# Two sequences through coupling, latent attention and an MLP on each core: x first in the load queue, latent products in 64-row pairs, other step orders, and constant bf16 products at twelve places of TensorE's order

## The chip, the cores and the metric

The kernel runs on the 8 cores of one Trainium2 chip. Each core has its own two sequences and all the weights; the cores exchange nothing. The time is device microseconds of the slowest core, the median of several executions. Engines are TensorE (PE, with its weight loads as PEld), VectorE (DVE), ScalarE (ACT), GpSimd (POOL) and SyncE (SP), which issues most DMAs.

## The reference

x is 16 sequences of 512 tokens with 256 features. Six stages follow each other, called A to F below:

```python
x = x + 0.5 * _L0_ffn_ref(_layernorm(x), ...)    # A: coupling, 3 cycles
x = x + _L0_attn_ref(_layernorm(x), ...)         # B: latent attention, rope, causal
x = x + 0.5 * _L0_ffn_ref(_layernorm(x), ...)    # C: as A
x = x + 0.5 * _L1_ffn_ref(_layernorm(x), ...)    # D
x = x + _L1_attn_ref(_layernorm(x), ...)         # E: strided attention, then E2: MLP
x = x + 0.5 * _L1_ffn_ref(_layernorm(x), ...)    # F: as D
```

The parts that the change touches:

```python
# coupling (A, C)
gf = _global_net(x.mean(axis=1, keepdims=True), gc_w1, ..., gc_b3)
for _ in range(3):
    tf = _coupling_net(out, cn_w1, ..., cn_b4)      # four layers: h1, h2, h3, tf
    coupling = 0.1 + adaptive_range * (0.7 * gf + 0.3 * tf - 0.5) * 2.0
    out = out + coupling * _twist(out)
# latent attention (B), 16 heads, causal
kv_c = x @ W_kv                                     # 64 wide
kv_c = kv_c * rsqrt(mean(kv_c * kv_c) + EPS) * g_kv
q_c = x @ W_q                                       # 128 wide
k_content, v = heads(kv_c @ W_kdec), heads(kv_c @ W_vdec)
q_content = heads(q_c @ W_qdec)
k_rope, q_rope = heads(x @ W_krope), heads(q_c @ W_qrope)
```

## The kernel before

Every piece of work is a step with a name, such as `1:content.B.0.k`: sequence 1, content product of stage B, group 0 of four heads, keys. Steps of the coupling stages carry cycle and half: `0:h1.A.2.1` is the first layer of sequence 0 in stage A, cycle 2, half 1 of the tokens. Four tables, `ORDER_PE`, `ORDER_DVE`, `ORDER_ACT` and `ORDER_POOL`, say in which order each engine does its steps for both sequences. Nothing is decided at run time: an engine does its table from front to back and waits, at each step, on the semaphores that this step needs. In TensorE's table each step has its PSUM bank behind an @, and `take` makes TensorE wait until whoever read the bank's last content is through.

A step on TensorE is a few products into one to four banks. ScalarE or DVE reads the banks out. h1 (L636) is four f32 products of 128x256, h2, h3 and tf (L650 to L663) are two, one and one. An f32 product stands as two records in the profile, so h1 has eight records of 256 columns. ScalarE turns tf into the coupling, and DVE's `mix` (L950) applies it to the transposed x; cycle k of h1 waits for the mix of cycle k - 1. `max` (L730) makes coarse scores for the rows' maxima, which DVE reduces (L1023), `shift` brings the maxima back, `exp` (L756) makes the scores again for ScalarE's exponential (L1326).

Weights come in two ways. ScalarE's queue issues the three parts of `first`, the weights of stage A. SP's queue issues the two halves of sequence 0's x, then those of sequence 1 and 28 loads of everything else, the last of them w_down. DVE's `prepare` waits for all three parts of `first` and derives seven constants (L1120 to L1127). `prepare_rest` waits for all the 28 loads (`dve.wait_ge(loaded, ALL_LOADS)`) and makes the other constants (L1135 to L1158); attention B can't begin before it.

The latent kv of sequence q is scaled by DVE (`latent_scaled`, L980) into 64 of 128 columns of `LTZ`, turned by TensorE (`kvt`) and copied to `KVT`, whose rows 0 to 63 are used. `content.B.g.k` is one product of all 128 rows, the lower half of `w_kdec` being zero; `values` uses rows 0 to 63.

At the end, stage F of each half (transposition xt.F, inner, eight relus on ScalarE that DVE weights and sums, mout) is added to X by DVE (L1086), and SP stores the four halves in the order sequence 0, half 0 and 1, then sequence 1:

```python
for q in range(N):
    for h in range(HALVES):
        read_out(sp, "mout", "F", q, h)
```

Of the kernel before, what the change touches and what calls it, by code (L numbers as in the profile page):

```python
# [49 lines left out]
0:h2.A.1.0@2 0:h2.A.1.1@0 1:back.A.0@2 0:h3.A.1.0@1 0:h3.A.1.1@0 0:tf.A.1.0@1 0:tf.A.1.1@0 1:xt.B.1@0 0:h1.A.2.0@0  # L50
1:xt.B.0@1 0:h1.A.2.1@2 1:rope.B.3.k@3 1:kv.B@2 1:ql.B@3 1:rope.B.0.k@2 1:rope.B.3.q@3 1:content.B.2.q@0 1:kvt.B@1
1:rope.B.2.q@2 1:content.B.3.q@4 1:v.B@6 1:content.B.0.q@5 1:content.B.3.k@0 1:content.B.2.k@1 1:rope.B.2.k@2
1:max.B.3.0@4 0:h2.A.2.1@0 1:content.B.0.k@3 1:rope.B.0.q@0 0:h2.A.2.0@2 1:max.B.3.1@4 0:h3.A.2.0@2 0:h3.A.2.1@3
0:tf.A.2.0@1 0:tf.A.2.1@2 1:max.B.3.2@4 1:shift.B.3@0 1:max.B.0.0@4 0:back.A.1@1 1:exp.B.3.0@4 1:exp.B.3.1@0
1:exp.B.3.2@4 1:max.B.0.1@0 1:max.B.0.2@4 1:rope.B.1.k@0 1:content.B.1.q@1 1:shift.B.0@2 1:content.B.1.k@3
1:max.B.2.0@4 1:sum.B.3.0@0 1:sum.B.3.1 1:sum.B.3.2 1:rope.B.1.q@1 1:exp.B.0.0@4 1:divide.B.3@0 0:xt.B.1@2
0:back.A.0@1 1:max.B.2.1@4 1:exp.B.0.1@0 1:exp.B.0.2@4 1:sum.B.0.0@0 0:xt.B.0@1 1:sum.B.0.1 1:max.B.2.2@4
1:sum.B.0.2 0:rope.B.0.k@1 0:ql.B@0 1:shift.B.2@1 1:max.B.1.0@4 0:rope.B.0.q@0 1:divide.B.0@1 0:kv.B@2 1:max.B.1.1@4
0:content.B.0.q@1 1:max.B.1.2@4 1:exp.B.2.0@0 1:shift.B.1@4 0:kvt.B@5 1:exp.B.1.0@0 1:exp.B.1.1@4 1:sum.B.2.0@0
# [5 lines left out]
1:tf.C.0.1@3 1:tf.C.0.0@2 0:shift.B.3@0 0:exp.B.0.0@4 0:exp.B.0.1@0 0:exp.B.0.2@4 1:h1.C.1.0@0 0:content.B.2.q@1
0:content.B.2.k@2 0:rope.B.2.k@3 1:h2.C.1.0@0 0:rope.B.2.q@1 1:h3.C.1.0@0 1:h1.C.1.1@3 1:tf.C.1.0@0 0:max.B.1.0@4
1:h2.C.1.1@1 0:sum.B.0.0@0 0:sum.B.0.1 1:h3.C.1.1@1 0:max.B.1.1@4 1:tf.C.1.1@1 0:sum.B.0.2 1:h1.C.2.0@2
0:divide.B.0@3 0:max.B.1.2@4 1:h2.C.2.0@2 1:h1.C.2.1@3 0:shift.B.1@2 0:max.B.2.0@4 1:h2.C.2.1@3 1:h3.C.2.0@2
1:h3.C.2.1@3 1:tf.C.2.0@2 0:max.B.2.1@4 0:max.B.2.2@0 0:exp.B.1.0@4 0:shift.B.2@0 1:tf.C.2.1@1 1:back.C.0@2
0:exp.B.2.0@4 0:exp.B.2.1@0 0:sum.B.1.0@4 1:xt.D.0@5 0:exp.B.2.2@0 1:inner.D.0@5 0:sum.B.2.0@6 0:exp.B.1.1@0  # L70
1:back.C.1@7 0:sum.B.2.1 0:sum.B.2.2 0:exp.B.1.2@0 0:divide.B.2@6 0:sum.B.1.1 1:xt.D.1@5 0:exp.B.3.0@0 1:inner.D.1@5
0:sum.B.1.2 1:mout.D.0@6 0:exp.B.3.1@0 0:sum.B.3.0@6 0:divide.B.1@4 0:exp.B.3.2@0 0:sum.B.3.1 1:mout.D.1@7
1:xt.E.0@4 0:sum.B.3.2 0:divide.B.3@0 0:att.B.1@0 0:att.B.0@1 1:xt.E.1@2 0:proj.B.1@0 0:proj.B.0@1 1:content.E.0.k@0
1:content.E.0.q@1 0:xt.C.1@2 1:content.E.3.k@3 0:xt.C.0@4 1:content.E.2.q@5 0:h1.C.0.1@2 0:gc.C.0@3 0:h1.C.0.0@0
# [5 lines left out]
1:exp.E.0.1@0 0:back.C.0@4 0:xt.D.1@5 1:max.E.3.0@0 0:inner.D.1@4 1:shift.E.3@5 0:xt.D.0@6 1:sum.E.0.0@7  # L80
0:inner.D.0@5 1:sum.E.0.1 1:exp.E.0.2@0 1:sum.E.1.0@6 1:exp.E.0.3@2 0:mout.D.1@4 1:exp.E.1.1@2 1:sum.E.0.2
1:sum.E.0.3 1:max.E.2.0@0 0:xt.E.1@7 1:divide.E.0@4 0:mout.D.0@5 1:sum.E.1.1 1:shift.E.2@7 1:exp.E.3.0@0
1:divide.E.1@5 1:sum.E.3.0@5 0:xt.E.0@4 1:exp.E.2.0@0 1:divide.E.3@5 0:content.E.0.k@4 0:content.E.1.q@5
0:content.E.3.k@6 0:content.E.1.k@7 0:content.E.2.q@4 0:content.E.3.q@5 0:max.E.1.0@0 0:content.E.2.k@4
# [5 lines left out]
0:sum.E.0.1 0:sum.E.0.2 0:exp.E.0.3@0 1:up.0.2@2 0:sum.E.0.3 1:up.0.0@3 0:divide.E.0@2 1:down.1@0 0:att.E.0@1  # L90
0:att.E.1@2 1:up.0.1@3 0:proj.E.1@2 0:proj.E.0@3 1:down.0@0 1:xt.F.1@1 0:xt.E2.1@2 0:xt.E2.0@3 1:inner.F.1@1
0:up.1.3@0 0:up.0.1@2 0:up.0.0@0 0:up.0.3@2 1:xt.F.0@0 0:up.1.1@1 1:inner.F.0@0 1:mout.F.1@2 0:up.0.2@1 0:up.1.2@3
0:up.1.0@4 0:down.0@2 1:mout.F.0@3 0:down.1@0 0:xt.F.0@1 0:inner.F.0@1 0:xt.F.1@0 0:inner.F.1@0 0:mout.F.0@1
0:mout.F.1@0
"""
# [1519 lines left out]
```

## Time and profile before

| what | value |
|---|---|
| median of 3 runs | 501.94 us (501.85 to 502.07) |
| the profiled execution | 503.31 us |
| its span on the slowest core, core 1 | 501.4 us |
| spans of the eight cores | 493.6 to 501.4 us |
| mean granted TensorE clock, core by core | 0.931 to 0.947 |
| PE busy | 429.8 us (86%) |
| DVE busy | 315.2 us (63%) |
| ACT busy | 266.8 us (53%) |
| POOL busy | 130.7 us (26%) |

The span runs from the first to the last instruction of the kernel on one core; the execution's time holds some us around it. Busy shares are means over six stages that differ. The granted clock is 1 for TensorE's full 2.4 GHz and 0.5 for 1.2 GHz. In rows of the trace, times are us from the span's start, and what stands behind "<-" in brackets is whose work ended the engine's idle time.

### The profile page before, as it was taken

What the parts mean: (1) busy time and instruction counts of PE and PEld (TensorE: products, weight loads), DVE (VectorE), ACT (ScalarE), POOL (GpSimd) and SP (SyncE); (2) the same over time, 40 slices, a digit from 0 to 9 for tenths busy, and PEclk for the clock granted to TensorE, in tenths of its full rate; (3) what the DMA queues carried; (4) which work ended last, traced back from release to release, by engine and by line L of the source; (5) the groups of instructions that cost most, each with busy time, mean ns of one, the idle gap of its engine ahead of it and who ended that gap; (6) DMA issues with size and microseconds to landing.
All of it is one profiled execution on the core that took longest, in us unless ns stands there. A gap on an engine that the chain in (4) does not pass through costs nothing.

```text
span 501.4 us, 8833 instructions; the slowest of 8 cores (493.6 to 501.4 us)
## 1 busy us (share of the span) xinstructions
PE 429.8 (86%) x3376; PEld 293.3 (58%) x3376; DVE 315.2 (63%) x690; ACT 266.8 (53%) x477; POOL 130.7 (26%) x141
## 2 busy tenths in 40 slices
PE   0998899879887999799797899968899899998953
PEld 0876664564455467657554676743464466887831
DVE  4325958978483597468767337689664730588384
ACT  1567635634324654854685175589654555157032
POOL 2820116423332460130343400011400130171040
PEclk9999999869798999899998699999997899999975
DMA  7780000000000000000000000000000000000002
...
DMA packets 8408, 9.70 MB, mean 19 GB/s; under 512 B 2160, under 2 KB 6832, under 8 KB 8368
## 3 DMA queue, kind: packets, MB, share of 16 engines
...
HBM read 8.10 MB, written 1.05 MB: 18 GB/s over the span
## 4 chain that ended last, share of the span: by engine, by line
PE 65%; DVE 18%; ACT 9%; issue 4%; DMA 2%; POOL 1%; SPq 0%; DVEq 0%; ACTq 0%
PE ps L587 58%; DVE MX L1023 4%; PE ps L616 4%; ACT PR L1326 4%; PE ps L602 3%; DVE other L1074 2%; DMA X<-in_L_attn_x 2%; DVE stats L938 1%; POOL rstd L1424 1%; DVE X L1113 1%; ACT other L1356 1%; DVE XN L946 1%; DVE SCRATCH L990 1%; DVE mv L928 1%; ACT other L1259 1%
## 5 line engine op out<-in xcount | busy, mean ns | idle before, releaser
L587 PE MATMUL ps<-QK 32*128 32x512 f32 (+6 forms) x1128 | 75.1, 371 | 16.1 <-DVE MX L1023 7.0
L1326 ACT ACTIVATE PR<-ps 128x1536 f32<-128x1536 f32 (+4 forms) x44 | 63.0, 1453 | 34.0 <-PE ps L587 33.9
L1424 POOL TENSOR_TENSOR rstd<-var,neg_half 128x2 f32<-128x2 f32 (+1 forms) x34 | 26.4, 777 | 200.2 <-DVE var L931 198.8
L587 PEld LDWEIGHTS ps<-QK 32*128 32x128 f32 (+1 forms) x1128 | 48.6, 202 | 48.5 <-issue 24.1
L1023 DVE TENSOR_REDUCE MX<-ps 128x4 f32<-128x2048 f32 (+3 forms) x32 | 46.8, 1485 | 15.8 <-PE ps L587 15.8
L587 PE MATMUL ps<-XT,first 128*128 128x256 f32 x192 | 48.9, 405 | 4.1 <-ACT other L1255 1.6
L587 PEld LDWEIGHTS ps<-XT,first 128*128 128x128 f32 x192 | 37.7, 202 | 12.4 <-issue 4.1
L587 PE MATMUL ps<-other,first 128*128 128x256 f32 x144 | 39.5, 394 | 2.5 <-ACT other L1245 1.5
L1031 DVE TENSOR_REDUCE MX<-ps 128x2 f32<-128x1024 f32 (+6 forms) x32 | 27.5, 903 | 20.4 <-PE ps L587 20.4
L616 PE MATMUL ps<-ident,XN 128*128 128x128 f32 x112 | 20.4, 321 | 20.9 <-DVE XN L946 19.0
L1461 POOL TENSOR_SCALAR_AFFINE_SELECT PR<-PR 128x512 f32<-128x512 f32 (+1 forms) x24 | 19.8, 827 | 64.8 <-ACT PR L1326 64.7
L1356 ACT ACTIVATE other<-ps,columns 128x256 f32<-128x256 f32 x64 | 31.3, 581 | 4.9 <-PE ps L587 4.9
L1239 ACT ACTIVATE other<-ps,first 128x256 f32<-128x256 f32 x48 | 20.1, 471 | 24.5 <-PE ps L587 24.5
L1446 POOL TENSOR_TENSOR SCRATCH<-SCRATCH 128x512 f32<-128x512 f32 x16 | 20.3, 1271 | 45.9 <-DVE SCRATCH L993 45.9
L616 PEld LDWEIGHTS ps<-ident,XN 128*128 128x128 f32 x112 | 15.3, 166 | 29.0 <-DVE XN L946 24.7
L1074 DVE SCALAR_TENSOR_TENSOR other<-other,columns 128x256 f32<-128x256 f32 x56 | 30.7, 548 | 1.7
L587 PEld LDWEIGHTS ps<-other,first 128*128 128x128 f32 x144 | 25.0, 189 | 10.1 <-ACT other L1245 4.4
L587 PE MATMUL ps<-XT,w_up 128*128 128x256 f32 x128 | 29.7, 382 | 0.0
L587 PE MATMUL ps<-w_down,other 128*128 128x256 f32 x128 | 28.3, 379 | 0.0
L587 PEld LDWEIGHTS ps<-XT,w_up 128*128 128x128 f32 x128 | 23.6, 190 | 4.8 <-issue 1.8
L587 PEld LDWEIGHTS ps<-w_down,other 128*128 128x128 f32 x128 | 24.2, 190 | 3.3
L955 DVE TENSOR_TENSOR other<-other,XT 128x256 f32<-128x256 f32 x24 | 10.0, 418 | 24.8 <-ACT other L1259 24.7
...
## 6 DMA issues: line engine op xcount, KB each, us to landing
X<-in_L_attn_x SPq DMA_DIRECT2D x4, 256.0 KB, 7.7
w_up<-in_L_attn_W SPq DMA_DIRECT2D x1, 1024.0 KB, 11.6
w_down<-in_L_attn_W SPq DMA_DIRECT2D x1, 1024.0 KB, 14.0
out<-X SPq DMA_DIRECT2D x4, 256.0 KB, 2.4
...
```

Of the source, the lines that this page charges most:

```text
L587: return pe.matmul(dst, lhsT, rhs, start=start, stop=stop, skip_group_check=True)
L602: last = pe.transpose(dst[:, t * P:(t + 1) * P], src(t), ident[:])
L616: last = pe.transpose(dst[:, f * HALF + t * P:f * HALF + (t + 1) * P], src[:, t, f * P:(f + 1) * P], ident[:])
L1023: last = dve.tensor_reduce(MX[:, q, t, MAX_ROW::ROWS], ps[:, b:b + 4, first[0]:first[0] + nk[0]], AX_X, ALU.max)
L1031: last = dve.tensor_reduce(MX[:, q, t0:t0 + len(parts), at], src.rearrange("p j (t k) -> p t j k", k=nk), AX_X, ALU.max)
L1074: last = dve.scalar_tensor_tensor(g, u[:, j, :], c_mw2[:, j:j + 1], g, ALU.mult, ALU.add)
L1239: last = act.activation(H1[:, q, h, m, :], src[:, m * HALF:(m + 1) * HALF], ACT.Gelu, bias=c_b1[:, m:m + 1])
L1326: last = act.activation(PR[0:m, own, first:first + heads, lo:T], ps[0:m, b + first:b + first + heads, 0:T - lo], ACT.Exp, scale=SCALE[s])
L1356: last = act.activation(U[:, q, h, j, :], src, ACT.Relu, scale=c_mw1[:, j:j + 1], bias=c_mb1[:, j:j + 1])
L1424: pool.tensor_tensor(rstd[:, q, own], var[:, q, own], neg_half[:, own], ALU.pow).then_inc(rstd_ready.sem, 1)
L1446: pool.tensor_tensor(a, a, b, ALU.add).then_inc(rope_sum.sem, 1)
L1461: pool.affine_select(out=p, in_=p, compare_op=ALU.is_ge, fill=0.0, base=0, pattern=[[0, 4], [0, n], [1, P]], channel_multiplier=-1).then_i ...
```

## The change

Five things change.

1. In the first block SP issues everything: sequence 0's x, then the two parts of `first` that the h layers use, then the part for the global net (`GC_PART`), which has a semaphore of its own, `loaded_gc`. Before, ScalarE's queue issued the parts of `first`. In the DVE table `prepare` now stands behind the normalisation of sequence 0.
2. `KVT` now holds the latent kv twice, in rows 0 to 63 and 64 to 127, as do `w_kdec` and `w_vdec`, each loaded twice. `content.B.g.k` is two products of 64 rows and 256 tokens, one on each half of the rows, into two banks; `values` alternates between the halves. DVE and ScalarE read content.B.g.k out of the two banks.
3. A new step `warm` does n products of the constants `mask_rows` and `ident_rows` (128 rows, bf16, 224 columns) into a bank that nobody reads: twelve steps with 118 products.
4. All four tables have a new order, and TensorE's has new banks.
5. `prepare_rest` now stands in DVE's table behind the mixes of cycle 0 of both sequences, before the mixes of cycle 1; before, it stood behind the mixes of cycles 0 and 1 of sequence 1.

```diff
-        w_vdec = sb("w_vdec", [64, 256])
+        w_vdec = sb("w_vdec", [P, 256])
...
-        FIRST_PARTS = ((0, 0, 832), (896, 832, 320), (1280, 1152, ins["first"].shape[1] - 1152))
+        FIRST_PARTS, GC_PART = ((0, 0, 832), (1280, 1152, ins["first"].shape[1] - 1152)), (896, 832, 320)
...
-            loads.append((w_kdec[:], ins["W_kdec_heads"]))
+            for a in (0, 64):
+                loads.append((w_kdec[a:a + 64], ins["W_kdec_heads"][0:64]))
...
-            loads.append((w_vdec[:], ins["L0_attn_W_vdec"]))
+            for a in (0, 64):
+                loads.append((w_vdec[a:a + 64], ins["L0_attn_W_vdec"]))
...
             def _(sp):
                 for h in range(HALVES):
                     load_x(sp, 0, h)
-
-            @block.scalar
-            def _(act):
                 for to, at, n in FIRST_PARTS:
-                    act.dma_start(first[:, to:to + n], ins["first"][:, at:at + n]).then_inc(loaded_first, 16)
+                    sp.dma_start(first[:, to:to + n], ins["first"][:, at:at + n]).then_inc(loaded_first, 16)
+                to, at, n = GC_PART
+                sp.dma_start(first[:, to:to + n], ins["first"][:, at:at + n]).then_inc(loaded_gc, 16)
...
+                def kept_warm(bank, n):
+
+                    if last_job[bank] is not None:
+                        pe.wait_ge(free[last_job[bank][0]], last_job[bank][1])
+                    for _ in range(n):
+                        mm(ps[:, bank, 0:2 * P - ROWS], mask_rows[:], ident_rows[:])
...
-                        product(key, [(w_kdec[:, own], KVT[:, q, :])])
+                        b = bank_of(*key)
+                        dst = take(b, *key, width=2)
+                        for a in range(2):
+                            rows = slice(64 * a, 64 * a + 64)
+                            last = mm(dst[:, a, 0:HALF], w_kdec[rows, own], KVT[rows, q, tokens(a)])
+                        last.then_inc(full[b], 1)
...
-                        for t in range(TT):
-                            last = mm(dst[:, t // 2, (t % 2) * C:(t % 2 + 1) * C], KVT[0:64, q, t * P:(t + 1) * P],
-                                      w_vdec[:])
+                        for t in (0, 2, 1, 3):
+                            rows = slice(32 * (t - t % 2), 32 * (t - t % 2) + 64)
+                            last = mm(dst[:, t // 2, (t % 2) * C:(t % 2 + 1) * C], KVT[rows, q, t * P:(t + 1) * P],
+                                      w_vdec[rows])
...
+                    if n == first_context:
+                        pe.wait_ge(loaded_gc, 16)
...
-                        last = dve.tensor_scalar(LTZ[:, q, t, 0:64], LT[:, q, 64 * t:64 * t + 64],
+                        own = LT[:, q, 64 * t:64 * t + 64].unsqueeze(1).broadcast_to([P, 2, 64])
+                        last = dve.tensor_scalar(LTZ[:, q, t, :].rearrange("p (a n) -> p a n", a=2), own,
                                                  rstd[:, q, t:t + 1], None, ALU.mult)
```

Of the tables, one line of DVE's before and one of it now:

```diff
-1:mix.A.0.1 1:mix.A.0.0 1:mix.A.1.1 1:mix.A.1.0 0:prepare_rest.B 0:mix.A.0.0 0:mix.A.0.1 1:mix.A.2.1 1:mix.A.2.0
+1:mix.A.0.1 1:mix.A.0.0 0:mix.A.0.0 0:mix.A.0.1 0:prepare_rest.B 1:mix.A.1.1 1:mix.A.1.0 0:mix.A.1.0 1:mix.A.2.1
```

What DVE does at the start, before (stats and variance of x, the seven constants of `prepare`, the normalisation into XN):

```order
L938 BN_STATS stats<-X 128x6 x2
L928 BN_AGGR mv<-stats 128x2 x2
L931 TENSOR_SCALAR var<-mv 128x2
L1120 TENSOR_SCALAR cn_w<-cn_w,first 64x128
L1121 TENSOR_SCALAR gc_w<-gc_w,first 64x128
L1122 TENSOR_SCALAR derived<-first 128x1
L1123 TENSOR_SCALAR derived<-first 128x1
L1125 TENSOR_SCALAR derived<-derived,first 128x1
L1126 TENSOR_SCALAR derived<-derived,first 128x1
L1127 TENSOR_SCALAR derived<-derived 128x1
L946 TENSOR_SCALAR XN<-X,mv,rstd 128x256 x4
```

And the same place of the changed kernel, whose line numbers are some 20 higher:

```order
L958 BN_STATS stats<-X 128x6 x2
L948 BN_AGGR mv<-stats 128x2 x2
L951 TENSOR_SCALAR var<-mv 128x2
L966 TENSOR_SCALAR XN<-X,mv,rstd 128x256 x4
L1145 TENSOR_SCALAR cn_w<-cn_w,first 64x128
L1146 TENSOR_SCALAR gc_w<-gc_w,first 64x128
```

The normalisation has moved ahead of `prepare`.

TensorE's last steps, before: products with w_down, mout (m_out), transpositions of XN (L616), inner (m_in).

```order
L587 MATMUL ps<-w_down,other 128x256 x16
L587 MATMUL ps<-m_out,other 128x256 x2
L587 MATMUL ps<-w_down,other 128x256 x16
L616 MATMUL ps<-ident,XN 128x128 x4
L587 MATMUL ps<-XT,m_in 128x256 x2
L616 MATMUL ps<-ident,XN 128x128 x4
L587 MATMUL ps<-XT,m_in 128x256 x2
L587 MATMUL ps<-m_out,other 128x256 x4
```

And now:

```order
L589 MATMUL ps<-w_down,other 128x256 x32
L589 MATMUL ps<-m_out,other 128x256 x2
L625 MATMUL ps<-ident,XN 128x128 x4
L589 MATMUL ps<-m_out,other 128x256 x2
L589 MATMUL ps<-XT,m_in 128x256 x2
L589 MATMUL ps<-ident_rows,mask_rows 128x224 x24
L625 MATMUL ps<-ident,XN 128x128 x4
L589 MATMUL ps<-ident_rows,mask_rows 128x224 x7
L589 MATMUL ps<-XT,m_in 128x256 x2
L589 MATMUL ps<-m_out,other 128x256 x2
L589 MATMUL ps<-ident_rows,mask_rows 128x224 x24
L589 MATMUL ps<-m_out,other 128x256 x2
```

Both w_down steps stand together, both mouts of sequence 1 behind them, and 24, 7 and 24 constant products before the last transposition, inner and mout.

## Rows read from the trace of the kernel before

**Rows 1.** The page: busy time by engine, and the granted clock in 40 slices.

```profile
PE 429.8 (86%) x3376; PEld 293.3 (58%) x3376; DVE 315.2 (63%) x690; ACT 266.8 (53%) x477; POOL 130.7 (26%) x141
PEclk9999999869798999899998699999997899999975
```

**Rows 2.** The cores: span, and mean granted clock.

```profile
core 1: 501.4 us, clock 0.931
core 2: 493.6 us, clock 0.947
```

**Rows 3.** Waits of TensorE: for whom, us in total, times, longest us.

```profile
PE ps L616 <- DVE XN L946: 19.0, 4, 12.3
PE ps L587 <- ACT PR L1326: 12.6, 12, 2.4
PE ps L587 <- DVE MX L1023: 7.0, 5, 2.2
```

**Rows 4.** Busy us by stretch (a:b, length, engines' busy us, clock, DMA share, GB/s).

```profile
12.28:66.27 53.99, 48.34 (x225) 39.22 (x226) 28.82 (x89) 34.44 (x88) 14.51 (x22) 1.00 0.37 109
66.27:160.00 93.73, 79.64 (x840) 49.58 (x843) 67.30 (x113) 40.88 (x57) 34.81 (x32) 0.87 0.01 1
```

**Rows 5.** The same columns: eight low stretches' sum, then two projections apart.

```profile
sum 68.10, PE 55.37 PEld 36.52 DVE 35.51 ACT 27.34 POOL 16.40; mean PE 6.92 PEld 4.57 DVE 4.44 ACT 3.42 POOL 2.05
...
281.80:285.10 3.30, 3.30 (x10) 2.65 (x9) 0.00 (x0) 0.66 (x2) 2.49 (x2) 0.52 0.00 0
285.10:286.83 1.73, 1.73 (x10) 1.52 (x9) 1.46 (x4) 0.00 (x0) 0.00 (x0) 1.00 0.00 0
```

**Rows 6.** Timeline of the start: start us, busy us, engine, line, what, idle before.

```profile
7.82 0.75 DVE L938 BATCH_NORM_STATS2 stats<-X 128x6 f32<-128x256 f32 x2 [5.54 <-DMA X<-in_L_attn_x]
...
11.49 1.38 DVE L946 TENSOR_SCALAR XN<-X,mv,rstd 128x256 f32<-128x256 f32 x4
...
14.42 3.75 PE L587 MATMUL ps<-XT,first 128*128 128x256 f32 x8 [0.17 <-ACT XT L1216]
```

**Rows 7.** Stretch from 3 to 4 us, columns as in the fourth group.

```profile
3.00:4.00 1.00, 0.00 (x0) 0.00 (x0) 0.00 (x0) 1.00 (x1) 0.00 (x0) 1.00 1.05 227
```

**Rows 8.** The page's DMA issues: KB each, median us from issue to landing.

```profile
w_down<-in_L_attn_W SPq DMA_DIRECT2D x1, 1024.0 KB, 14.0
```

**Rows 9.** Timeline: the last load, and DVE's mixes and `prepare_rest`.

```profile
24.13 0.67 SPq L1516 DMA_DIRECT2D w_down<-in_L_attn_W  x1
...
42.59 0.42 DVE L955 TENSOR_TENSOR other<-other,XT 128x256 f32<-128x256 f32 x1 [7.66 <-ACT other L1259]
...
43.97 2.21 PE L587 MATMUL ps<-XT,first 128*128 128x256 f32 x9 [1.62 <-ACT other L1255]
...
45.52 0.21 DVE L1135 TENSOR_REDUCE derived<-ident 128x1 f32<-128x64 f32 x1
...
50.07 0.91 DVE L1158 MEMSET MX<- 128x1024 f32 x1 [0.16 <-issue]
```

**Rows 10.** Timeline of TensorE: two content.B.k steps, then one values step.

```profile
162.80 1.98 PE L587 MATMUL ps<-other,w_kdec 128*128 128x512 f32 x4
...
184.46 1.99 PE L587 MATMUL ps<-w_vdec,other 64*128 64x256 f32 x8
```

**Rows 11.** Stretch from 90 to 100 us, columns as in the fourth group.

```profile
90.00:100.00 10.00, 7.65 (x114) 5.01 (x113) 9.95 (x15) 6.51 (x12) 3.98 (x4) 0.86 0.00 0
```

**Rows 12.** Timeline of the tail.

```profile
485.58 1.11 PE L616 MATMUL ps<-ident,XN 128*128 128x128 f32 x4 [4.65 <-DVE XN L946]
...
487.47 2.05 PE L587 MATMUL ps<-XT,m_in 128*128 128x256 f32 x4 [0.78 <-ACT XT L1210]
...
494.34 2.07 PE L587 MATMUL ps<-m_out,other 128*128 128x256 f32 x4 [2.81 <-DVE other L1074]
...
496.55 0.69 DVE L1086 TENSOR_TENSOR X<-ps,X 128x512 f32<-128x512 f32 x1 [1.54 <-PE ps L587]
```

**Rows 13.** The page's DMA issues: the four stores.

```profile
out<-X SPq DMA_DIRECT2D x4, 256.0 KB, 2.4
```

More of the change, by code:

```diff
@@ L50 @@
[L50 to L59, printed above, removed]
@@ L65 @@
[L65 to L74, printed above, removed]
@@ L80 @@
[L80 to L84, printed above, removed]
@@ L90 @@
[L90 to L94, printed above, removed]
+0:xt.A.0@0 0:xt.A.1@1 0:h1.A.0.0@0 0:h1.A.0.1@1 1:xt.A.1@2 0:gc.A.0@3 1:xt.A.0@0 1:h1.A.0.1@1 0:gc.A.1@0 1:gc.A.0@2
@@ new lines @@
+0:sum.B.1.1 1:back.C.1@4 1:xt.D.0@6 0:exp.B.2.1@0 1:inner.D.0@4 0:sum.B.2.0@6 1:xt.D.1@7 0:exp.B.2.2@0 1:inner.D.1@7
+0:sum.B.2.1 0:exp.B.3.0@0 0:sum.B.2.2 1:mout.D.0@4 0:exp.B.3.1@0 0:sum.B.3.0@4 0:divide.B.2@6 0:exp.B.3.2@0
+0:sum.B.3.1 1:mout.D.1@7 0:exp.B.1.2@0 0:sum.B.3.2 1:xt.E.0@6 0:warm.W.4.7@7 0:divide.B.3@7 1:xt.E.1@0 0:sum.B.1.2
+1:content.E.2.k@6 1:content.E.0.q@7 0:divide.B.1@0 1:content.E.3.q@1 0:att.B.0@0 0:att.B.1@2 1:content.E.0.k@3
+0:proj.B.1@0 0:proj.B.0@1 1:max.E.0.0@4 1:v.E@0 1:content.E.1.q@1 0:xt.C.1@0 1:max.E.0.1@2 1:content.E.3.k@6
@@ new lines @@
+0:warm.W.6.11@7 1:exp.E.1.0@1 1:sum.E.2.0@0 1:exp.E.1.1@6 0:back.C.0@5 1:exp.E.0.0@1 0:xt.D.1@6 1:sum.E.1.0@5
+0:inner.D.1@0 1:divide.E.2@6 1:sum.E.1.1 0:xt.D.0@7 1:max.E.3.0@1 1:divide.E.1@5 1:sum.E.0.0@6 0:inner.D.0@7
+1:shift.E.3@1 1:exp.E.0.1@2 1:exp.E.0.2@0 0:mout.D.1@2 1:sum.E.0.1 1:sum.E.0.2 1:exp.E.3.0@0 1:exp.E.0.3@4
+0:mout.D.0@7 1:sum.E.3.0@0 0:warm.W.7.12@3 1:divide.E.3@7 1:sum.E.0.3 0:xt.E.1@0 0:xt.E.0@7 1:divide.E.0@1
+0:warm.W.8.3@6 0:content.E.1.k@0 1:att.E.0@1 0:content.E.3.q@2 0:content.E.1.q@0 0:v.E@1 0:max.E.1.0@3
@@ L127 @@
-0:normal.F.1 0:relu.F.0.1 0:relu.F.0.2 0:relu.F.0.3 0:relu.F.1.0 0:relu.F.1.1 0:relu.F.1.2 0:relu.F.1.3 0:mout.F.0
-0:mout.F.1
+0:stats.A.0 0:stats.A.1 0:normal.A.0 0:normal.A.1 0:prepare.A 1:stats.A.0 1:stats.A.1 1:normal.A.0 1:normal.A.1
+1:mix.A.0.1 1:mix.A.0.0 0:mix.A.0.0 0:mix.A.0.1 0:prepare_rest.B 1:mix.A.1.1 1:mix.A.1.0 0:mix.A.1.0 1:mix.A.2.1
+0:mix.A.1.1 1:back.A.1 1:mix.A.2.0 1:stats.B.1 1:back.A.0 1:stats.B.0 1:normal.B.1 1:normal.B.0 0:mix.A.2.0
+0:mix.A.2.1 0:back.A.0 0:stats.B.0 1:latent.B 1:rope.B.0.k 1:kvt.B 1:rope.B.2.k 1:rope.B.2.q 1:content.B.2.q
@@ new lines @@
+0:mix.C.1.0 1:shift.E.2 1:max.E.1.0 1:max.E.1.1 0:mix.C.2.1 1:shift.E.1 0:back.C.1 0:stats.D.1 0:mix.C.2.0
+0:normal.D.1 0:back.C.0 0:stats.D.0 0:normal.D.0 1:divide.E.2 0:relu.D.1.0 1:max.E.3.0 0:relu.D.1.1 1:divide.E.1
+1:shift.E.3 0:relu.D.1.2 0:relu.D.1.3 0:relu.D.0.0 0:relu.D.0.1 0:mout.D.1 0:relu.D.0.2 0:relu.D.0.3 0:stats.E.1
+0:mout.D.0 0:stats.E.0 0:normal.E.1 1:divide.E.3 0:normal.E.0 1:divide.E.0 0:content.E.1.k 0:content.E.3.q
+0:content.E.1.q 0:max.E.1.0 0:content.E.2.k 0:max.E.1.1 0:content.E.0.q 0:shift.E.1 0:content.E.0.k 1:proj.E.1
```

225 lines of the change are left out of this document (125 added, 100 removed).

## The prediction, made before the changed kernel was run

> **What bounds the kernel now.** I read the page first [rows 1]: TensorE (PE) is busy for 429.8 of 501.4 us, VectorE (DVE) for 315.2 by the same part of the page, so a us saved on TensorE's chain counts and one saved elsewhere counts only where TensorE waits for it. The second row shows that TensorE isn't granted its full clock all the time. Then the cores [rows 2]: core 2 runs the same program 7.8 us faster than core 1, at a mean clock of 0.947 against 0.931. In lost clock time that is (1 - 0.931) x 501.4 = 34.6 us against 26.2 us, so 8.4 us less loss goes with 7.8 us less span: some 0.9 us for each. Then TensorE's waits [rows 3]: 19.0 us for DVE's normalised rows (12.3 of it the start), 12.6 us for ScalarE's exponentials, 7.0 us for DVE's row maxima. By stage [rows 4]: 54.0 - 48.3 = 5.7 us of idle in the first coupling stage (stage A) after the start, 93.7 - 79.6 = 14.1 us in the part of attention B up to 160 us. Last the low stretches [rows 5]: the sum row is over eight stretches with the clock at its lower level, 1.2 GHz, 68.1 us long, in which TensorE was busy 55.4 us. What that costs is in the two rows below: eight records of 256 columns take 3.30 us at the lower level and 1.73 us at 2.4 GHz.
>
> **1. The start.** Before, x's first half is in use at 7.82 us, its normalisation starts at 11.49 and the first h1 product at 14.42, 2.93 us later [rows 6]; between, DVE did the seven `prepare` instructions, for which all three parts of `first` had to land. Now x stands alone at the head of SP's queue, `first` behind it, and `prepare` behind the normalisation. While x and `first` came by two queues, the core moved 227 GB/s [rows 7]; if x has this alone from 2.5 us on, the first 256 KB are there at about 3.7 us and usable at 4.2 (an estimate), the second half at 5.4, the 416 KB with h1's weights at about 7.3, before h1 needs them. Statistics, variance and the power of the second half end near 6.6 us, the normalisation starts at 6.7, and with the same 2.93 us h1 starts at 9.6: **-4.8 us**. If x comes no sooner (0.79 to 7.8 us as before) only `prepare`'s place is left, about -1. h1's first group took 3.75 us (start 14.42, [rows 6]) where later ones take 1.73, so the lower level holds there though the page's clock row reads 9; it stays, since the start is cold as before. What the queue does by the Trainium skill ("DMA: Bandwidth & Descriptors", the part on arbitration): each DMA engine takes turns among the queues that it has work for, packet by packet. By that, x alone in front gets the whole rate, and the trace agrees as far as it goes: x took 7 us while `first` ran beside it.
>
> **2. What is late next: the loads.** `prepare_rest` on DVE waits for all loads. The last is w_down, issued at 24.13 and landing 14.0 us later, at 38.1 [rows 8, 9]. Before, DVE reached `prepare_rest` at 45.52, after four mixes of which two are cycle 1 of sequence 1, and it ran to 50.98: 5.46 us. Now the step stands after the mixes of cycle 0 of both sequences and ahead of 1:mix.A.1.1. In TensorE's order 8 h1, 7 h2, 7 h3 and 7 tf stand ahead of 1:h1.A.2.1, which needs this mix. By 1.73 us an h1 (the first 3.75), half that for an h2 and a quarter for h3 and tf, 31 us with the transpositions and the gc products, TensorE is there at 9.6 + 31 + 1 = 41.6 us. SP issues five DMAs more than before (three parts of `first`, a second w_kdec and w_vdec); only the last two are behind the heap of bytes, so I let the last landing slip to 39. Then DVE is through at 39 + 5.46 = 44.5, and the mix takes 1.38 us until TensorE goes on (42.59 to 43.97 in [rows 9]): 45.8. TensorE waits **4.3 us** where it waited 1.62. The other waits of the stage, 5.7 - 1.6 = 4.1 us, I leave as they are: 4.3 - 1.6 = **+2.7 us**. From below: if the loads land by 33, nothing of it (and -2 more); from above: landing at 42 makes +5.
>
> **3. The latent products.** content.B.k was one product of 128x512, two records, 1.98 us for two steps less the tail of the last, so 0.95 us each; values(B) was eight records of 64 rows, 1.99 us, 1.8 by starts [rows 10]. Two row groups of 64 that work side by side halve both: 8 x 0.47 + 2 x 0.9 = 5.6 us less work. No 64-row pair is in this trace; from below the gain is nothing, if the halves run one after the other, and from above 5.6. That strips of 32 rows overlap is in the kernel's own scores, so I take the upper end, less a switch: at each change from whole rows to pairs and back TensorE must finish what runs. Consecutive full-row steps overlap by some 0.16 us of tail at their joint; losing half of that at 16 new joints costs 1.3 us. Sum **-4.3 us**. The Trainium skill ("TensorEngine Tiling (Array Packing)", Key Properties) says that changing the tiling mode drains TensorE, while tiles of one mode work in parallel; by it the joints between q and k products lose their overlap entirely and the sum would be about -3. The rest: DVE writes 128x128 instead of 128x64 in four small scalings, and content.B.k takes two banks; under 0.3 us each, behind other work.
>
> **4. Warm matmuls and the clock.** 118 products of 128x224 in bf16. A transposition of 128 columns takes 1.11 / 4 = 0.28 us at the lower level [rows 12], so 0.14 at the higher; between nothing and 0.22 (256 columns in f32, [rows 5]) I take 0.14: 16.5 us in all, inside waits if these are as long as the table supposes. Without the tail, the low stretches on core 1 lose (68.1 - 13.5) / 2 = 27 us of clock, on core 2 some 8 less. If the warm steps save a third of core 1's, 9 us of loss, that is -8 us by 0.9. Against it, the 4.3 us wait in A has no warm step, nor has the wait at the start of B (5): each will leave a low stretch of its own, +1.5 us each. **-5 us**; ends: 0 and -15.
>
> **5. The start of attention B.** Before, the remains of sequence 0's stage A stood between sequence 1's first maxima, and DVE was still nearly full there (9.95 of 10 us, [rows 11]). Now stage A is finished first, and the second max step of group 2 takes the same four banks as the first with one short product between. DVE has four ropes, four splits and the statistics ahead of it, by my count some 20 us after kv, where TensorE arrives after 18. **+1 us**, between 0 and +6. For the new orders elsewhere I take nothing, -6 to +6: the steps are the same, and most waits in [rows 3] are of the same two kinds.
>
> **6. The tail.** xt.F.1, inner.F.1 and the last mout ran at the lower level: 1.11, 2.05 and 2.07 us, after waits of 4.65 and 2.81 us [rows 12]. Now 24 + 7 warm products stand before the last inner, and 24 before the last mout. 24 are 3.4 us; before the last transposition there are also mout twice, a transposition and an inner, 3.7 us at full clock: 7.1 in all, as long as the way from down to xt (4.65 + what ran in it), so they just fit. Three groups at full clock save 0.5 + 1.0 + 1.0 = -2.5. But DVE's 0:mout.F.1 (0.69 us) now stands ahead of the last relu, on the way to the last mout: +0.6. And SP stores in the order half 0, half 1 of sequence 0, then sequence 1; half 0 is now the last to be ready, so all four stores wait for it where three did. From the last DVE add (ends 497.24) to 501.4 three stores took 4.2 us, one takes 2.4 [rows 13]: 0.9 us for one more. **-1.0 us.**
>
> **Sum.** -4.8 + 2.7 - 4.3 - 5 + 1 - 1.0 = -11.4: span 490.0 instead of 501.4. The profiled execution took 503.31, 1.9 us around its span and 1.4 above the median of 501.94, so against the median I predict **490.5 us**.
>
> **Rivals.** (a) The waits are long enough and the clock holds nearly everywhere: term 4 is -15, or the loads don't gate and -4 comes back: 478 to 484. For it: twelve places chosen at waits; against: the low stretches at 97 to 114 us lie among many waits of 2 us and less, not one long one. 0.2. (b) The clock doesn't answer, or the new waits give back what the old ones lose: term 4 is 0, and part of the 16.5 us of warm products falls on the path: 490.5 + 5 + 2 = 497.5. 0.2. (c) The pairs don't overlap, and term 3 is 0 or a little over it: 495; 0.08. (d) The other side: at B's maxima TensorE waits for DVE. Every one of the eight groups (four for each sequence) has two such hand-overs; if the loss of fillers lengthens each by more than 0.75 us, 8 x 2 x 0.75 = 12 us eats the gain, and at 1.0 us each the time is 506. For it: DVE at 9.95 of 10 [rows 11]; against: over the whole stretch from 66 to 160 us DVE is busy for 67.3 of 93.7 us [rows 4], and 7.0 us is all that TensorE waited for these maxima in the whole kernel [rows 3]. 0.07. (e) The change moves the time by no more than 0.2%, when gains and (b) to (d) meet: 0.04.
>
> **Numbers.** My own sum 0.41, (a) 0.2, (b) 0.2, (c) 0.08, (d) 0.07, (e) 0.04. 0.2% is 1.0 us, about what a measurement of this kernel tells from no change. (d), (e) and half of (b)'s upper end lie above 500, the best of (a) below 479; so the range is 479 to 500. Faster 0.87, same 0.04, slower 0.09.
>
> **What would show it.** Right: h1 starts at 9 to 10 us; one wait of 3 to 6 us on TensorE near 42 with DVE's mix as its releaser, `prepare_rest` starting when w_down lands; content.B.k steps near 0.5 us; a mean clock of 0.95 to 0.965; the last inner and mout near 1.1 us with four stores behind the last add. Wrong: x landing at 7 us or later, a clock below 0.94, DVE idle before `prepare_rest` of less than 2 us, or TensorE's waits for maxima beyond 15 us.

## The result, and the profile after

The changed kernel takes **474.2 us** (median of 4 runs, 473.4 to 474.9) against 502.0 us in the same session: a ratio of 0.9447, 95% interval 0.9427 to 0.9467. The forecast was 490.5, with a range of 479 to 500. The time fell by 27.8 us where 11.4 were forecast. In some executions, of the kernel before above all, the cores of a die run at a lower granted clock and take some per cent longer; these are left out of every median and ratio, and where the kernel before has no others, in experiments 1 to 4, times stand against the 502.0 us here.

The page first, the rows of [rows 1]:

```profile
PE 422.5 (90%) x3510; PEld 289.3 (61%) x3510; DVE 313.7 (67%) x690; ACT 265.0 (56%) x477; POOL 130.2 (28%) x141
PEclk9998899995999999999999999999999999999996
```

TensorE's busy time fell by 7 us, with 118 constant products more than before, and the span by 30. The clock row is at 5 in the tenth slice (106 to 118 us) and at 9 from the eleventh to the last but one. The cores, against [rows 2]:

```profile
core 3: 471.1 us, clock 0.977
core 5: 471.6 us, clock 0.971
```

All eight lie between 468.5 and 471.6 us; before, they spread over 7.8 us. Core 5 is the one profiled. Its waits on TensorE, against [rows 3]:

```profile
PE ps L625 <- DVE XN L966: 13.2, 7, 6.7
PE ps L589 <- DVE other L1099: 7.7, 5, 2.8
PE ps L589 <- DVE XT L977: 6.7, 2, 5.8
PE ps L589 <- ACT PR L1355: 6.0, 8, 1.2
PE ps L589 <- DVE MX L1048: 4.7, 6, 2.1
```

The waits for exponentials halved, from 12.6 to 6.0 us. New is a single wait of 5.8 us for a mix.

**Where the time went.** The span is cut at the same steps in both traces: the first kv product of sequence 1, the end of att.B of sequences 1 and 0, of att.E of 1 and 0, and the last down. Before (columns as in the fourth group; the length minus PE's busy time is its idle time):

```profile
69.55:179.50 109.95, 95.86 (x1048) 57.64 (x1047) 77.42 (x135) 51.46 (x67) 44.83 (x41) 0.89 0.01 1
179.50:281.15 101.65, 89.56 (x1040) 61.54 (x1039) 71.04 (x136) 61.30 (x100) 28.85 (x29) 0.93 0.01 2
281.15:389.08 107.93, 98.45 (x588) 61.22 (x587) 69.16 (x151) 67.07 (x126) 14.54 (x14) 0.95 0.00 1
389.08:431.48 42.40, 40.09 (x230) 27.05 (x230) 15.05 (x35) 21.88 (x35) 6.49 (x6) 0.96 0.00 1
431.48:478.50 47.02, 45.28 (x217) 39.30 (x217) 33.74 (x85) 18.86 (x44) 14.73 (x15) 1.00 0.00 1
sum 408.95, PE 369.24 PEld 246.74 DVE 266.40 ACT 220.57 POOL 109.43; mean PE 73.85 PEld 49.35 DVE 53.28 ACT 44.11 POOL 21.89
```

And after (the third stretch of before is two here):

```profile
69.90:168.62 98.72, 90.91 (x1140) 53.17 (x1139) 76.85 (x133) 48.70 (x61) 45.76 (x42) 0.93 0.01 2
168.62:263.07 94.45, 87.41 (x986) 57.84 (x986) 68.20 (x135) 61.54 (x104) 29.97 (x31) 1.00 0.01 2
263.07:294.77 31.70, 31.32 (x161) 23.35 (x160) 18.36 (x38) 18.41 (x47) 1.49 (x2) 1.00 0.00 1
294.77:349.87 55.10, 50.58 (x358) 30.26 (x357) 40.13 (x95) 39.60 (x67) 10.41 (x10) 1.00 0.01 1
349.87:401.35 51.48, 49.78 (x317) 31.78 (x317) 24.92 (x52) 27.75 (x41) 6.51 (x6) 1.00 0.00 1
401.35:446.79 45.44, 43.64 (x210) 37.93 (x209) 32.68 (x82) 18.83 (x44) 14.55 (x14) 1.00 0.00 1
```

From kv to the last down it was 408.95 us and is 376.89: 32.1 us, more than the whole gain, since the stretch ahead of it (69.55 to 69.90) and the tail (22.9 to 24.8) each got longer. Two things shrank. Idle time: 39.7 to 23.3 us; there were 17 waits over 1 us with 28.1 us in all, and there are 6 with 8.6. And clock loss, length times (1 - clock): 26.3 to 6.9 us. These are the slowest cores; core 1 of before was also the one that lost most clock.

Why a wait vanished is read here in one case; the others weren't read one by one. In TensorE's table before, 1:shift.B.3 (L602) stood right behind the last max product of its group:

```profile
94.87 0.33 PE L587 MATMUL ps<-mask_rows,ident_rows 32*128 32x128 bf16 x16
97.42 0.90 PE L602 MATMUL ps<-ident,MX 128*128 128x128 f32 x3 [2.22 <-DVE MX L1023]
```

After, a content product and two sums of sequence 1 (`PR,VB`) stand between them, 3.2 us of work already due (at half the clock on this core; on core 3, at full clock, 1.7 us, and no wait either), and the same reduction on DVE costs nothing:

```profile
111.49 0.50 PE L589 MATMUL ps<-mask_rows,ident_rows 32*128 32x128 bf16 x16
...
113.07 3.20 PE L589 MATMUL ps<-PR,VB 128*32 128x512 f32 x16
116.20 0.66 PE L611 MATMUL ps<-ident,MX 128*128 128x128 f32 x4
```

**Where it went on the other side.** h1 began at 8.85 us, 5.6 earlier than in [rows 6], and all of that was gone by kv, mostly in the wait that ends at 47.21. DVE stood in `prepare_rest` until w_down had landed, and the mix that TensorE needed was queued behind it:

```profile
40.35 0.22 DVE L1160 TENSOR_REDUCE derived<-ident 128x1 f32<-128x64 f32 x1 [5.90 <-DMA w_down<-in_L_attn_W]
...
44.91 0.91 DVE L1183 MEMSET MX<- 128x1024 f32 x1 [0.16 <-issue]
...
46.64 0.42 DVE L977 TENSOR_TENSOR XT<-XT,other 128x256 f32<-128x256 f32 x1
```

```profile
47.21 2.05 PE L589 MATMUL ps<-XT,first 128*128 128x256 f32 x4 [5.78 <-DVE XT L977]
```

And the tail, DVE's rows first, then TensorE's and SP's (against [rows 12]):

```profile
457.73 1.42 DVE L1111 TENSOR_TENSOR X<-ps,X 128x512 f32<-128x512 f32 x2
459.19 0.41 DVE L1097 TENSOR_SCALAR other<-other,columns 128x256 f32<-128x256 f32 x1
...
462.23 0.69 DVE L1111 TENSOR_TENSOR X<-ps,X 128x512 f32<-128x512 f32 x1
...
466.01 0.69 DVE L1111 TENSOR_TENSOR X<-ps,X 128x512 f32<-128x512 f32 x1 [2.05 <-PE ps L589]
```

```profile
458.72 2.46 PE L589 MATMUL ps<-ident_rows,mask_rows 128*128 128x224 bf16 x24
464.02 1.85 PE L589 MATMUL ps<-m_out,other 128*128 128x256 f32 x4 [2.84 <-DVE other L1099]
```

DVE has no idle time between 454 and 464 us: it is the bound there, and three of the four additions stand in its way to the last weighted sum. TensorE waits 2.84 us behind the 24 constant products, which were over 2.8 us too soon, and the last mout still runs at 1.2 GHz for most of it (1.85 us for four records).

### The profile page after: what moved, and what is told of

Its sections match the earlier page's. It is cut to its first block and busy times, and to the rows that moved or that the text cites. A ratio compares the mean times of both kernels' runs of the same rounds, so it can differ in the third digit from the quotient of the medians.

```text
span 471.6 us, 9100 instructions; the slowest of 8 cores (468.5 to 471.6 us)
## 1 busy us (share of the span) xinstructions
PE 422.5 (90%) x3510; PEld 289.3 (61%) x3510; DVE 313.7 (67%) x690; ACT 265.0 (56%) x477; POOL 130.2 (28%) x141
## 5 line engine op out<-in xcount | busy, mean ns | idle before, releaser
L589 PE MATMUL ps<-QK 32*128 32x512 f32 (+6 forms) x1128 | 71.3, 355 | 12.2 <-ACT PR L1355 6.0
L589 PEld LDWEIGHTS ps<-QK 32*128 32x128 f32 (+1 forms) x1128 | 45.1, 191 | 39.6 <-issue 17.9
L589 PEld LDWEIGHTS ps<-XT,first 128*128 128x128 f32 x192 | 37.5, 201 | 14.4 <-issue 7.2
L975 DVE TENSOR_TENSOR other<-other,XT 128x256 f32<-128x256 f32 x24 | 10.1, 422 | 38.3 <-ACT other L1284 38.1
L625 PE MATMUL ps<-ident,XN 128*128 128x128 f32 x112 | 19.0, 298 | 13.3 <-DVE XN L966 13.2
L589 PE MATMUL ps<-w_down,other 128*128 128x256 f32 x128 | 28.1, 379 | 0.0
L625 PEld LDWEIGHTS ps<-ident,XN 128*128 128x128 f32 x112 | 13.4, 150 | 23.5 <-DVE XN L966 17.4
```

Source lines behind the costliest of these rows:

```text
L589: return pe.matmul(dst, lhsT, rhs, start=start, stop=stop, skip_group_check=True)
L625: last = pe.transpose(dst[:, f * HALF + t * P:f * HALF + (t + 1) * P], src[:, t, f * P:(f + 1) * P], ident[:])
L975: dve.tensor_tensor(wt, tf, second_half, ALU.mult)
```

## The experiments

**1 to 4: the parts, one undone or one alone.** Undone in the changed kernel: the warm steps, and the pairs.

```diff
-0:warm.W.0.3@7 ... 0:warm.W.11.24@7
```

> The changed kernel without its twelve warm steps (118 products). Theory 1, the new orders made most of the gain by shortening TensorE's waits, and the clock follows from fewer waits: 475 to 480 us, mean clock 0.96 or more. Theory 2, the warm products hold the clock and that is most of the gain: 485 to 492 us, mean clock near 0.94 as before the change.

```diff
-                            rows = slice(64 * a, 64 * a + 64)
+                            rows = slice(0, 64)
```

> The changed kernel with both halves of each latent product on rows 0 to 63, so that no two row groups can work side by side; same data, same number of products. If the pairs overlap and TensorE is the bound: content.B.k steps of 0.95 us instead of 0.6, values of 1.8 instead of 1.1, together 8 x 0.35 + 2 x 0.8 = 4.4 us of TensorE's work, and the time 3 to 4.5 us above the changed kernel's, 477 to 479. If TensorE's work is hidden behind other waits there: under 1.5 us.

Alone in the kernel before: x first, with `prepare` behind the normalisation; and the four tables and the banks.

> The kernel before with one part of the change: x first on SP's queue, the three parts of the first weights behind it, the seven prepare instructions behind the normalisation. Theory: the first h1 starts 5 to 5.5 us sooner, and all of it is kept, as the old order reaches prepare_rest only after the loads have landed (45.5 - 5.2 = 40.3 us against a landing at 38 to 40): 502 - 4.5 = 497.5 us. Rival: the loads land at 40 or later and prepare_rest gives it back: 499 to 501.

> The kernel before with the four new tables and banks, without warm steps, pairs or the new load queue. Theory 1, orders made most of the gain: 482 to 488 us. Theory 2, warm products did: 495 to 500 us.

Measured, on one chip: without warm steps 477.6 us (476.7 to 478.6), without pairs 479.6 (477.7 to 481.9), **the new orders alone 476.8** (475.2 to 478.3). The first theories of 1 and 4 hold; in 4 the gain was even larger than the 482 to 488 that it named, and experiment 2 came out just above its 477 to 479. So the tables and the banks alone make 25 of the 28 us, without one constant product; tables and banks were not tried apart. The waits are short: the first row answers the 12.6 us of [rows 3]. And the loss of clock goes with them: from kv to the last down, core 3 is idle for 28.2 us and loses 2.2 + 4.7 = 6.9 us of clock, as much as the changed kernel.

```profile
PE ps L585 <- ACT PR L1324: 7.7, 9, 1.4
66.95:291.40 224.45, 206.97 (x2246) 132.12 (x2245) 163.35 (x305) 128.88 (x211) 77.20 (x74) 0.99 0.01 2
291.40:447.67 156.27, 145.55 (x851) 98.88 (x850) 97.75 (x227) 86.21 (x150) 31.48 (x30) 0.97 0.00 1
```

What x first is worth alone stays open, and with it the forecast of experiment 3: it has no median that could be compared. On the six cores whose mean clock was above 0.92, h1 began at 9.2 to 10.1 us, some 4 to 5 us sooner, and yet their spans were 492.4 to 500.5 us, where the eight of before had 493.6 to 501.4. Open is also how much of the orders' gain is waiting and how much clock.

**5 to 8: the two waits that the profile after shows.** The changed kernel again as a yardstick, then `prepare_rest` behind the mixes of cycle 1 of sequence 1:

```diff
-0:mix.A.0.1 0:prepare_rest.B 1:mix.A.1.1 1:mix.A.1.0 0:mix.A.1.0
+0:mix.A.0.1 1:mix.A.1.1 1:mix.A.1.0 0:prepare_rest.B 0:mix.A.1.0
```

then DVE's additions and SP's stores in the order of the tail:

```diff
-1:mout.F.0 1:mout.F.1 0:relu.F.0.0 0:relu.F.0.1 0:relu.F.0.2 0:mout.F.1 0:relu.F.0.3 0:mout.F.0
+0:relu.F.0.0 0:relu.F.0.1 0:relu.F.0.2 0:relu.F.0.3 1:mout.F.1 1:mout.F.0 0:mout.F.1 0:mout.F.0
...
-                for q in range(N):
-                    for h in range(HALVES):
+                for q, h in ((1, 1), (1, 0), (0, 1), (0, 0)):
```

and both.

> The changed kernel once more, unaltered, as the yardstick of the three that follow. All theories: 474 us.

> The changed kernel with prepare_rest moved in DVE's table from before 1:mix.A.1.1 to behind 1:mix.A.1.0. Theory 1, the early start is eaten by DVE, which stands in prepare_rest for the last weight load (landed at 40.25 us) while TensorE waits 5.78 us for the mix behind it: the wait shrinks to about 1 us, latent kv of sequence 1 begins near 66 instead of 69.9, and the kernel takes about 470. Theory 2, stage B is bound by DVE's maxima, which begin no sooner because prepare_rest itself is no sooner: the projection moves but the first att.B does not, and the kernel stays at 474.

> The changed kernel with DVE's three additions 1:mout.F.1, 1:mout.F.0 and 0:mout.F.1 moved behind its last weighted sum, just ahead of 0:mout.F.0, and SP's stores in the order in which the halves are now done. Theory 1, DVE is the bound of the last 10 us: its two additions of sequence 1, 2.1 us, leave the way of the last mout, 469.5 to 472. Theory 2, the additions only change place: three of them now stand ahead of the last one and its store, and the gain ahead of mout is given back behind it, 474.

> The two edits together. If both first theories hold, their gains add: 466 to 469. If the second ones, 474.

Medians: 474.7, **468.4**, 472.0 and **463.9** us; ratios to before 0.9458 (0.9409 to 0.9506), 0.9332 (0.9284 to 0.9381), 0.9391 (0.9319 to 0.9464) and 0.9258 (0.9201 to 0.9314). Both first theories hold, and the gains add within the spread: 6.3 and 2.7 alone, 10.8 together. The 2.7 by itself is within the intervals of these ratios; what shows it is the tail, 20.6 to 22.1 us on the eight cores with the new order where the yardstick has 24.1 to 26.3. With the rest later, TensorE goes from one h1 into the next without a wait, and `prepare_rest` begins at 43.47, when its loads are there:

```profile
40.09 1.89 PE L588 MATMUL ps<-XT,first 128*128 128x256 f32 x8
42.24 3.62 PE L588 MATMUL ps<-XT,first 128*128 128x256 f32 x16
```

kv begins at 62.85 us, and at 70.69 on the slowest core of the yardstick, and att.B of sequence 1 ends at 157.8 instead of 165.2: the second theory, that DVE's maxima hold B back in any case, falls. In the tail order the last mout waits 0.67 us instead of 2.84 and runs in 1.13 instead of 1.85, and all additions stand in one row behind the last sum:

```profile
459.44 2.87 DVE L1110 TENSOR_TENSOR X<-ps,X 128x512 f32<-128x512 f32 x4
459.46 1.13 PE L588 MATMUL ps<-m_out,other 128*128 128x256 f32 x4 [0.67 <-DVE other L1098]
460.15 2.55 SPq L1548 DMA_DIRECT2D out<-X  x4
```

**9 and 10: where in the program the orders gain.** Near 0:tf.C.1.1 there is a place where all four old and new tables have done the same steps (274 of TensorE's 406). New tables up to it and old ones behind, and the reverse, in the kernel before.

> The kernel before with the new tables (without warm steps) up to the point near 0:tf.C.1.1 where all four old and new tables have done the same steps, and the old tables behind it. The new orders as a whole took some 25 us off. Theory 1, the gain is a sum of shorter waits and of the clock that follows them, made where the waits are: two thirds of the waits lie ahead of the cut, so 484 to 488 (in the clean runs). Theory 2, the gain lies in one place, the crowded stretch behind 0:att.B in which stage C of one sequence meets E of the other, and that stands mostly behind the cut: 495 to 500.

> The reverse: the old tables up to the same cut, the new ones behind it. Theory 1: 492 to 496, and the gains of both halves add up to that of the whole. Theory 2: 478 to 484.

Measured: new up to the cut **485.5 us**, ratio 0.9664 (0.9645 to 0.9682); new from the cut 503.3, ratio 0.9996 (0.9972 to 1.002). Up to the cut and behind it, before on core 1, then new ahead on core 1, then new behind on core 3:

```profile
69.55:318.61 249.06, 222.74 (x2260) 146.33 (x2259) 168.46 (x313) 133.91 (x216) 77.67 (x74) 0.92 0.01 1
318.61:478.50 159.89, 146.50 (x859) 100.41 (x859) 97.94 (x228) 86.66 (x151) 31.77 (x31) 0.97 0.00 1
```

```profile
66.50:294.20 227.70, 210.20 (x2244) 132.73 (x2242) 163.37 (x305) 128.64 (x210) 77.17 (x74) 0.98 0.01 2
294.20:455.60 161.40, 146.64 (x860) 102.28 (x860) 98.17 (x229) 87.09 (x150) 31.78 (x31) 0.97 0.00 1
```

```profile
68.00:312.95 244.95, 217.37 (x2261) 142.14 (x2260) 168.18 (x313) 133.83 (x216) 77.80 (x74) 0.94 0.01 1
312.95:470.90 157.95, 147.35 (x851) 100.14 (x851) 97.15 (x226) 85.72 (x151) 31.44 (x30) 0.96 0.00 1
```

The first theory has the first half right (it said 484 to 488) and the second wrong: it said 492 to 496. The gain lies mainly in attention B and the part of stage C ahead of the cut, 249 to 228 us on core 1, of which 26.3 - 17.5 = 8.8 are idle time; another 2 to 3 us come ahead of kv. Core 1 isn't the slowest of experiment 9: in each execution one core took 483.6 to 484.0 us and the other seven 473.7 to 481.5. The new half behind the cut is 2 us shorter by itself, and its tail 2.5 us longer than before, so the time stays. The halves make 17 and 0, the whole 25: behind the cut the whole took 156.3 us, where old tables behind new ones took 161.4 and new ones behind old ones 158.0. Why the new tables gain 5 us there behind new ones and 2 behind old ones isn't shown. The changed kernel took 152.0 there on core 5, at a clock of 1.00 where these are at 0.96 and 0.97; that is a matter of the core and not of the kernel, since core 3 took 4.5 us more in the same execution:

```profile
290.54:447.02 156.48, 148.58 (x882) 101.45 (x881) 97.75 (x227) 86.14 (x150) 31.45 (x30) 0.97 0.00 1
```

**11: the old order with its waits filled.** Six constant-product steps of 8 to 20 in the kernel before, ahead of six waits of 1.7 to 2.9 us.

```diff
-1:shift.B.3@0
+0:warm.W.0.14@1 1:shift.B.3@0
...
-1:mout.D.1@7
+0:warm.W.5.20@5 1:mout.D.1@7
```

> The kernel before with 77 constant products put ahead of six of its own long waits (1:shift.B.3, 1:exp.B.3.0, 1:exp.B.0.2, 1:max.B.1.2, 1:exp.B.2.0 of 1.7 to 2.2 us, 1:mout.D.1 of 2.9 us): orders and waits stay. Theory 1, the clock falls because TensorE stands still at these waits, and keeping it busy there holds it: low stretches between kv.B and att.B of sequence 0 shrink from 37 us to under 20 us, and the time falls by 6 to 10 us, to about 494. Theory 2, the clock goes down in that stretch for another reason and constant products change nothing: 501 to 503.

Measured: **493.5 us**, ratio 0.9821 (0.9795 to 0.9846), spans of 489.4 to 491.5 us in the profiled execution. The same two stretches as the first two of before above, now on core 1:

```profile
68.00:176.00 108.00, 97.14 (x1105) 58.60 (x1104) 77.46 (x135) 51.41 (x67) 44.99 (x41) 0.95 0.01 2
176.00:274.40 98.40, 88.22 (x1061) 60.99 (x1060) 71.57 (x136) 61.18 (x100) 29.20 (x29) 0.98 0.01 2
```

The order and what DVE and ScalarE deliver are as before, only TensorE doesn't stand still at these six places; the clock goes from 0.89 and 0.93 to 0.95 and 0.98. The first theory holds: in this kernel the clock falls because of the waits, and filling six of them is worth 9 us of the time. The gain shows mostly as the slow cores coming level with the fast one of [rows 2], which took 107.0 and 98.5 us for these stretches without any products; the median of all cores falls by less, from 497.1 to 490.4 us.

**12: the changed kernel with x last.** The parts of `first` on ScalarE's queue again, `prepare` ahead of the normalisation.

```diff
-                    sp.dma_start(first[:, to:to + n], ins["first"][:, at:at + n]).then_inc(loaded_first, 16)
+                    act.dma_start(first[:, to:to + n], ins["first"][:, at:at + n]).then_inc(loaded_first, 16)
```

> The changed kernel with the parts of first issued by ScalarE again and prepare ahead of the normalisation. Theory 1, the early start is eaten by the wait for prepare_rest: the first h1 begins at 14.4 instead of 8.9, the wait ahead of 1:h1.A.2.1 all but goes, and the time stays at 473 to 475. Theory 2, the start carries through: 479.

Measured: 471.9 us, ratio 0.9393 (0.9371 to 0.9414) against 0.9447 (0.9427 to 0.9467) of the changed kernel. The median core began h1 at 13.8 us and kv at 67.0, where the changed kernel had 9.2 and 68.5: starting 4.6 us later, the stage ends 1.5 us sooner, because the loads are there when DVE asks for them: it waits at most 1.3 us ahead of `prepare_rest` on any core, where it waited 3.3 to 5.9. The time is below the 473 to 475 that the first theory named; in this change, as it stands, x first costs some 2 to 3 us.

**13 to 16: each part undone where nothing covers it.** A new yardstick with both edits of 8, and from it x last, no pairs and no warm steps, on one chip.

> The version with both edits (prepare_rest later, DVE's additions and the stores in the order of the tail) once more, as the yardstick for the next three. All theories: 463 to 466.

> The yardstick with the parts of first issued by ScalarE again and prepare ahead of the normalisation. Theory 1, x first is worth its 4.8 us once no load is waited for in A: h1 begins at 13.7 instead of 8.9, kv.B near 67 instead of 62.7, and the time is 4 to 5 us longer. Theory 2, the end of the weight loads sets the start of B in any case: no difference.

> The yardstick with content.B.k and values on rows 0 to 63 alone. Theory 1, the pairs save what their steps show, 8 times 0.43 and 2 times 0.85 us: 5 us longer. Theory 2, DVE is the bound of stage B, and what TensorE saves there turns into waits: within 1.5 us.

> The yardstick without the twelve warm steps. Theory 1, with the shorter waits the clock mostly holds by itself, and the products give back only the low stretches at the end and in C: 2 to 4 us longer. Theory 2, they carry the clock: the mean clock falls from 0.98 to 0.95 and the time grows by 8 us or more.

| kernel | median, us | ratio to before (95%) | against the yardstick, us |
|---|---|---|---|
| both edits | 463.5 | 0.9246 (0.9211 to 0.9282) | |
| x last | 468.2 | 0.9332 (0.9298 to 0.9366) | +4.7 |
| no pairs | 469.8 | 0.9359 (0.9319 to 0.9399) | +6.3 |
| no warm steps | 467.4 | 0.9334 (0.9291 to 0.9376) | +3.9 |

The first theories hold: each part is worth something once nothing waits for a load behind it. With x last, h1 begins 4.3 and kv 3.8 us later on the median core. The pairs by their steps, with pairs and then without:

```profile
72.55 0.70 PE L588 MATMUL ps<-other,w_kdec 64*128 64x256 f32 x4
...
77.39 1.13 PE L588 MATMUL ps<-w_vdec,other 64*128 64x256 f32 x8
```

```profile
72.09 1.13 PE L588 MATMUL ps<-other,w_kdec 64*128 64x256 f32 x4
...
77.19 1.99 PE L588 MATMUL ps<-w_vdec,other 64*128 64x256 f32 x8
```

Eight times 0.43 and twice 0.86 make 5.2 us, and the time says 6.3. Part of that is clock: the slowest core without pairs ran at 0.975, the other seven at 0.978 to 0.993, and by the median of all cores the difference is 3.2 us (460.4 to 463.6). The form undone here is not that of before: two halves one after the other start 1.06 us apart, where the one product of 128 rows took 0.86. Without warm steps the clock is 0.957 to 0.971 by core, with them 0.977 to 0.986: they give the clock its last two per cent and don't carry it.

## Why the prediction was wrong, by its steps

The direction was right and the size wrong by a factor of 2.4; the time fell below the range.

- **Term 5, "for the new orders elsewhere I take nothing", is the step that failed.** With the banks they alone are worth 25 us (experiment 4), 17 of them with the new tables up to the cut in stage C alone (9). The reason given, that the steps are the same and the waits of two kinds, doesn't carry: 39.7 us of waits between kv and the last down were there to be taken, in 17 single places over 1 us, each of which can be looked up in both tables, such as 1:shift.B.3. The bound of 6 us had no row behind it. For the start of B the term, +1, was about right: the second max step of group 2 waited 2.07 us at 90.68.
- **Term 4, the clock, was mis-sized, and its cause half seen.** It asked what the constant products would save, 5 us; they save 3.9 (16). But the loss of clock fell from 26.3 to 6.9 us, and most of that needs no constant product: with the orders alone it was 6.9 on core 3 of experiment 4, without warm steps 380.04 x 0.03 = 11.4 on core 3 of experiment 1. Over all cores of the profiled executions it was 17 to 26 us before, 5 to 12 with the orders alone, and 5 to 7 in the changed kernel.

```profile
71.29:451.33 380.04, 351.71 (x3111) 230.94 (x3110) 261.24 (x532) 214.81 (x359) 108.75 (x104) 0.97 0.01 1
```

  What one us of lost clock costs differs by stretch, and 0.9 from [rows 2] isn't far off: cores 5 and 3 of the same execution differ by 98.7 - 93.6 = 5.1 us from kv to att.B for 6.9 us more of loss, 0.74 each, and behind the cut by 156.5 - 152.0 = 4.5 us for 4.7 us of loss. By that an estimate of the clock's part in the 32.1 us is 19.4 x 0.74 = 14.4 or more, up to some 18. Shorter waits are 11.4 more (39.7 to 28.3 without warm steps, on core 3 of experiment 1; the rest of the fall to 23.3 is waiting that the constant products fill), the pairs 3.5. The three make 29 to 33 us; how they divide the gain more finely isn't shown. The price of a product was too high as well: 24 take 2.46 us, 0.10 each and not 0.14, so the 24 before the last mout end too soon.
- **Term 1, the start,** -5.6 where -4.8 was said: h1 at 8.85. x was in use at 3.65 us, after a wait of 1.37 us. By the Trainium skill ("DMA: Bandwidth & Descriptors", Queues, rings and completion order) a DMA engine takes turns among the queues that it has work for, packet by packet. The trace agrees: without a second queue's loads beside it, x was in use 4.2 us sooner than the 7.82 us of [rows 6].
- **Term 2, what is late next,** right in mechanism and less than half of what came: a wait of 5.78 us where 4.3 was said, since w_down landed at 40.25 and not at 39; and TensorE ran at 1.2 GHz behind it. From h1 to kv the stage took 61.1 instead of 55.1 us, +5.9 where +2.7 was said, so terms 1 and 2 give +0.4 where -2.1 was said. What wasn't thought through is what this means: the wait ends with a load, so nothing saved ahead of it can count. Experiments 6, 12 and 14 show it from three sides: with the wait out of the way x first is worth 4.7 us, with it in place less than nothing.
- **Term 3, the pairs,** -4.3 was said; by starts of steps eight content.B.k went from 0.86 to 0.63 us and two values from 1.92 to 1.07, which is 3.5. The step behind content.B.k starts 0.07 us before its end where it was 0.16 before. By the Trainium skill ("TensorEngine Tiling (Array Packing)", Key Properties) a change of tiling mode drains TensorE; the trace agrees in part, as the overlap shrinks and isn't quite gone. -3 was the sum by that rule, and the measured one lies between.
- **Term 6, the tail,** had the wrong sign: -1.0 was said and it is +1.9 (22.9 to 24.8 us). The clock gave 0.45 + 0.92 + 0.22 = 1.6 us and not 2.5, since the last mout still ran mostly at the lower level, and DVE's additions were priced at 0.6 where three of them, 2.1 us, lie ahead of the last weighted sum. I had counted one of the three, and not that DVE had become the bound. Experiment 7 takes 2.7 us of it back.

Of the rivals, (a) came nearest, and for another reason: the clock did hold nearly everywhere, but the loads did gate, and it was mostly the orders that made the clock hold; its 478 to 484 was still too long. (b) falls with experiments 4 and 11, (c) with 15, (d) with the waits for maxima, 4.7 us where 7.0 were, (e) with the result. None of the signs of being wrong that the prediction names occurred: x landed early, DVE waited 5.90 us ahead of `prepare_rest`, and the clock was above 0.94. They watched the terms that had been priced, and the one put at nothing had no sign.
